# Softmax denominators as a 33rd value column, and scores issued in blocks of three

### What does this kernel compute?

```python
# layer 0
q, k, v = Wq @ x + bq, Wk @ ctx + bk, Wv @ ctx + bv       # 16 heads, d = 16
attn = softmax(q^T k / 4 with mask)                       # 512 x 512 for each head
mean, ex2 = attn @ v, attn @ (v * v)
std  = sqrt(relu(ex2 - mean * mean))
x1   = (masked_instance_norm(x) * std + mean) * mask
# layer 1
q, k, v = Wq1 @ x1 + b, Wk1 @ ctx + b, Wv1 @ ctx + b      # 32, 32 and 256 channels
out  = v @ softmax(q^T k)^T + x1
```

### What does the change do?

The values get a 33rd column of ones, so that the attention matmul gives the denominator as well; the denominators' own rounds, PSUM bank, 0/1 matrix and copies go. A round of attention is now two heads (33 columns each, in tiles that start at columns 0 and 64) for one block of 128 keys, and eight pairs of heads write two PSUM banks in turn. An iteration has 22 blocks in place of 32 steps: three ring jobs in a row (scores, or in two blocks v or v2 first), then one or two rounds of attention, then at most one small job. s2 and t2 become four one-bank jobs each. The biases of v and v2 are added after attention, per channel, and the values are copied out of PSUM by ACT. mean, ex2 and den_dram get two buffers each, and moments and denominators are moved by DMA after each pair of heads (6 DMAs each) in place of after each group of four.

```diff
-STEPS = 2 * HEADS
-GROUP = 4
+STEPS = HALF * KB
+COLS = 2 * D + 1
+BLOCKS = 22
+UNITS = (2, 2, 1, 1, 2, 2, 1, 2, 1, 1, 2, 1, 2, 1, 1, 2, 1, 1, 2, 1, 1, 2)
 AT = {
-    ("q", 0): -69, ("q", 1): -66, ("k", 0): -57, ("k", 1): -44, ("v", 0): -14, ("shift", 0): -10, ("shift", 1): 5,
-    ("k2", 0): 42, ("v2", 0): 46, ("v2", 1): 46, ("q2", 0): 55, ("s2", 0): 59, ("s2", 1): 63, ("t2", 0): 66,
-    ("t2", 1): 67, ("o2", 0): 70, ("o2", 1): 74,
+    ("q", 0): -49, ("q", 1): -47, ("k", 0): -33, ("k", 1): -30, ("shift", 0): -7, ("shift", 1): 1, ("k2", 0): 28,
+    ("q2", 0): 38, ("s2", 0): 40, ("s2", 1): 42, ("s2", 2): 43, ("s2", 3): 44, ("t2", 0): 46, ("t2", 1): 47,
+    ("t2", 2): 48, ("t2", 3): 49, ("o2", 0): 51, ("o2", 1): 52,
+    ("v", 0): -9, ("v2", 0): 32,
...
-for _t in range(STEPS):
-    JOBS += [("st", 0, _t), ("mx", 1, _t)] + FILLERS[_t]
+SCORES = [_job for _t in range(STEPS) for _job in (("st", 0, _t), ("mx", 1, _t))]
+BLOCK_JOBS, _next = [], 0
+for _m in range(BLOCKS):
+    _jobs = [BIG[_m]] if _m in BIG else []
+    _count = RING - len(_jobs)
+    BLOCK_JOBS.append(_jobs + SCORES[_next:_next + _count])
+    _next += _count
+JOBS = [_job for _m in range(BLOCKS) for _job in BLOCK_JOBS[_m] + [FILLERS[_k] for _k in FILLERS if _k == _m]]
...
+_order = [(-1, STEPS - 2), (-1, STEPS - 1)] + [(0, _u) for _u in range(STEPS - 2)]
+ATTEND = [_order[sum(UNITS[:_m]):sum(UNITS[:_m + 1])] for _m in range(BLOCKS)]
...
-        att = ctx.enter_context(nc.psum_tensor("att", [P, T], fp32))
-        den = ctx.enter_context(nc.psum_tensor("den", [P, T], fp32))
+        atts = [ctx.enter_context(nc.psum_tensor(f"att{p}", [P, T], fp32)) for p in range(2)]
...
-            def compact(d, g):
+            def compact(d, p, j):
...
+                for a in range(2):
+                    for m, dst in enumerate((means[p], ex2s[p])):
+                        sp.dma_start(dst[D * j:D * j + D, a, :], raw[j % 2][STRIP * a + D * m:STRIP * a + D * m + D, :])\
+                            .then_inc(moments_in[j % 2].sem, 16)
+                    sp.dma_start(den_dram[p][HALF * a + j:HALF * a + j + 1, :],
+                                 raw[j % 2][STRIP * a + 2 * D:STRIP * a + COLS, :]).then_inc(moments_in[j % 2].sem, 16)
...
-            def attend(d, p, sub, odd):
+            def attend(d, p, u):
+                h, kb = divmod(u, KB)
+                pe.wait_ge(*exp_done.after(d, u + 1))
                 if kb == 0:
...
-                for i in range(GROUP):
-                    head = HALF * (i % 2) + PAIRS * g + i // 2
-                    last = nc.tensor.matmul(att[32 * i:32 * i + 32, :], values[p][:, kb, head, :],
-                                            probs[sub % 2][:, odd, i, :], start=(kb == 0), stop=(kb == KB - 1))
+                for a in range(2):
+                    last = nc.tensor.matmul(atts[h % 2][STRIP * a:STRIP * a + COLS, :], values[p][:, kb, HALF * a + h, :],
+                                            probs[h % 2][:, kb, a, :], start=(kb == 0), stop=(kb == KB - 1))
-            def denominators(d, sub, odd):
...
+                for m in range(BLOCKS):
+                    for kind, off, n in BLOCK_JOBS[m]:
...
+                        if kind == "st":
+                            scores(b, p, n)
+                        elif kind == "mx":
+                            maxima(b, 1 - p, n)
+                        else:
+                            big(b, kind, off, n)
+                    for off, u in ATTEND[m]:
+                        if exists(b + off):
+                            attend(b + off, (p + off) % 2, u)
+                    if m in FILLERS:
+                        kind, off, n = FILLERS[m]
+                        if exists(b + off):
+                            filler(b, kind, off, n)
```

More of the change, by code:

```diff
@@ L50 @@
 RING = 3
+BLOCKS = 22
+UNITS = (2, 2, 1, 1, 2, 2, 1, 2, 1, 1, 2, 1, 2, 1, 1, 2, 1, 1, 2, 1, 1, 2)
+assert len(UNITS) == BLOCKS and sum(UNITS) == STEPS
 AT = {
[3 rows of a table removed]
[L60 to L64, removed]
@@ L74 @@
-JOBS = []
-for _t in range(STEPS):
-    JOBS += [("st", 0, _t), ("mx", 1, _t)] + FILLERS[_t]
[4 rows of a table added]
+    "load q": -52, "load k": -37, "load maskrow 0": -32, "load maskrow 1": -21, "load v": -11, "load x": 22,
+    "load ctx 1": 15, "mask": 24, "x sums 0": 28, "x sums 1": 29, "mean^2": 31, "sqrt": 33, "scale 0": 45,
+    "result": 53,
+    "v^2": -8, "mask x 0": 25, "mask x 1": 25, "mean 0": 30, "mean 1": 30, "var 0": 32, "var 1": 32,
+    "invert": 24, "ex2": 30, "stats": 30, "clamp": 33, "x scale": 34, "x shift": 35, "x mask": 35, "scale 1": 45,
@@ new lines @@
+    "store q": -46, "store k": -29, "stack 0": -28, "stack 1": -20, "shift 0": -6, "shift 1": 2, "pack den": 22,
+    "spread inv": 28,
+}
+BIG = {AT[_kind, 0] % BLOCKS: (_kind, -(AT[_kind, 0] // BLOCKS), 0) for _kind in ("v", "v2")}
+FILLERS = {_when % BLOCKS: (*_job[:1], -(_when // BLOCKS), _job[1]) for _job, _when in AT.items()
+           if isinstance(_job, tuple) and _job[0] not in ("v", "v2")}
+SCORES = [_job for _t in range(STEPS) for _job in (("st", 0, _t), ("mx", 1, _t))]
+BLOCK_JOBS, _next = [], 0
@@ L79 @@
+PAIR_END = {_m: (-_off, _us // KB) for _m in range(BLOCKS) for _off, _us in ATTEND[_m] if _us % KB == KB - 1}
+assert len(PAIR_END) == HALF
 FIRST, LAST = -3, B + 1
@@ L156, in build @@
                    for p in range(2)] for h in range(2)]
-    den_dram = nc.dram_tensor("den_dram", (HEADS, T), fp32, kind="Internal").ap()
+    den_dram = [nc.dram_tensor(f"den_dram{p}", (HEADS, T), fp32, kind="Internal").ap() for p in range(2)]
     inv_dram = nc.dram_tensor("inv_dram", (HEADS, T), fp32, kind="Internal").ap()
@@ L238, in build @@
         shift_in = [Tally(f"shift_in{h}", 32) for h in range(2)]
-        moments_in = [Tally(f"moments_in{n}", 16 * HEADS) for n in range(2)]
-        den_out, den_in = Tally("den_out", 16 * GROUP), Tally("den_in", 16)
+        moments_in = [Tally(f"moments_in{n}", 16 * 6 * HALF // 2) for n in range(2)]
+        den_in = Tally("den_in", 16)
         inv_out, inv_in = Tally("inv_out", 16), Tally("inv_in", 16 * CH)
@@ L356, in pack_denominators @@
[L356 to L367, removed]
+            def compact(d, p, j):
+                sp.wait_ge(*att_copied.after(d, j + 1))
+                if j == 0:
+                    sp.sem_inc(turns, 1)
+                    sp.wait_ge(*x_shifted.after(d - 1, 0))
+                    sp.sem_inc(turns, 1)
+                    sp.wait_ge(*den_in.after(d - 1, 0))
+                for a in range(2):
[4 more added lines that the diff above has]
+                                 raw[j % 2][STRIP * a + 2 * D:STRIP * a + COLS, :]).then_inc(moments_in[j % 2].sem, 16)
@@ L368, in pack_denominators @@
+            def pack_denominators(d, p):
+                for n in range(2):
+                    sp.wait_ge(*moments_in[n].after(d + 1, 0))
+                    sp.sem_inc(turns, 1)
                 sp.wait_ge(*inv_out.after(d, 0))
-                sp.dma_start(dens[:, :], den_dram.rearrange("h (c t) -> (h c) t", t=HEADS * T // P))\
+                sp.dma_start(dens[:, :], den_dram[p].rearrange("h (c t) -> (h c) t", t=HEADS * T // P))\
                     .then_inc(den_in.sem, 16)
@@ L387, in body @@
             def body(b, p):
-                for t in range(STEPS):
+                for m in range(BLOCKS):
+                    if m in PAIR_END:
+                        later, j = PAIR_END[m]
+                        if exists(b - later):
+                            compact(b - later, (p + later) % 2, j)
+                    when = AT["pack den"]
+                    d = due(b, m, when)
+                    if d is not None:
+                        pack_denominators(d, parity(p, when))
+                    d = due(b, m, AT["spread inv"])
+                    if d is not None:
+                        spread_inverses(d)
+                    for half in range(2):
+                        when = AT[f"shift {half}"]
+                        d = due(b, m, when)
+                        if d is not None:
+                            load_shift(d, parity(p, when), half)
                     when = AT["store q"]
-                    d = due(b, t, when)
+                    d = due(b, m, when)
                     if d is not None:
@@ L393, in body @@
                     when = AT["store k"]
-                    d = due(b, t, when)
+                    d = due(b, m, when)
                     if d is not None:
                         store_parts(1, d, parity(p, when))
[L397 to L430, removed]
+                    for half in range(2):
+                        when = AT[f"stack {half}"]
+                        d = due(b, m, when)
+                        if d is not None:
+                            load_stack(d, parity(p, when), half)
             iterations(sp, body)
@@ L459, in project_T, with big @@
                 return last
+            def big(b, kind, off, n):
+                d = b + off
```

(144 more changed lines are left out.)

214 lines of the change are left out of this document (84 added, 130 removed).

### Where does the old version spend its time?

How to read it: one execution, slowest core, us unless ns; L and a number is a source line. 1 busy time by engine, 2 the same in 40 slices (tenths; PEclk the granted TensorE clock), 3 DMA queues, 4 the chain that set the end, 5 groups by cost and what they waited for, 6 DMA issues and landing times.

```text
span 1582.2 us, 22458 instructions
## 1 busy us (share of the span) xinstructions
PE 1408.2 (89%) x7648; PEld 507.9 (32%) x7648; DVE 967.2 (61%) x1146; ACT 836.1 (53%) x1121; POOL 202.8 (13%) x154
## 2 busy tenths in 40 slices
PE   4579999989899899999999899998989989898983
PEld 1223233323333233333333233332323333232331
DVE  4666675756657575664757666575666757575323
ACT  1025655555565555555556555555555555565652
POOL 3000020201111020110201011020111102011101
PEclk8679999999999998999999999999999999999997
DMA  5664636353553635355363545426364551531120
GB/s 163 131 138 117 119 107 133 93 133 86 122 113 116 127 93 132 86 121 114 98 137 90 139 88 121 113 86 139 83 154 83 125 118 61 110 81 45 47 68 14
DMA packets 108400, 167.82 MB, mean 106 GB/s; under 512 B 23904, under 2 KB 29808, under 8 KB 108160
## 3 DMA queue, kind: packets, MB, share of 16 engines
q1 hardware_dynamic: 79360, 114.41, 34.6%
q10 hardware_dynamic: 28928, 51.91, 10.0%
HBM read 105.39 MB, written 44.07 MB: 94 GB/s over the span
## 4 chain that ended last, share of the span: by engine, by line
PE 54%; DMA 11%; SPq 10%; DVE 9%; ACT 7%; issue 6%; ACTq 2%; POOL 0%; DVEq 0%; POOLq 0%
PE den L555 10%; PE att L545 10%; PE ring L515 8%; PE ring L456 7%; PE ring L501 7%; PE ring L449 6%; SPq L352 6%; PE ring L531 5%; DMA shift<-neg_max 4%; DVE row_max L917 4%; SPq L320 3%; ACT probs L600 3%; DMA parts_k<-split 3%; DVE x L960 1%; DMA q_stack<-shift 1%
## 5 line engine op out<-in xcount | busy, mean ns | idle before, releaser
L917 DVE TENSOR_REDUCE row_max<-ring 128x2 f32<-128x1024 f32 x512 | 619.3, 1221 | 182.3 <-PE ring L531 178.7
L600 ACT ACTIVATE probs<-ring 128x1024 f32<-128x1024 f32 x512 | 519.4, 1023 | 391.5 <-PE ring L515 382.6
L515 PE MATMUL ring<-q_stack,k_stack 51*128 51x512 f32 x1024 | 264.0, 512 | 71.4 <-DMA q_stack<-shift 39.2
L545 PE MATMUL att<-probs,values 128*32 128x512 f32 x2048 | 282.6, 625 | 2.3 <-ACT probs L600 1.8
L555 PE MATMUL den<-probs,pick 128*32 128x512 f32 x2048 | 284.4, 628 | 0.2 <-ACT den_rows L708 0.2
L531 PE MATMUL ring<-k_stack,q_stack 49*128 49x512 f32 x1024 | 224.3, 436 | 39.2 <-ACT probs L600 12.1
L515 PEld LDWEIGHTS ring<-q_stack,k_stack 51*128 51x128 f32 x1024 | 98.4, 188 | 443.7 <-issue 229.1
L531 PEld LDWEIGHTS ring<-k_stack,q_stack 49*128 49x128 f32 x1024 | 102.3, 197 | 73.9 <-ACT probs L600 24.5
L501 PE MATMUL ring<-probs2T,values 128*128 128x512 f32 x256 | 116.5, 598 | 3.5 <-issue 3.5
L794 POOL TENSOR_TENSOR xs<-xs,mask_b 128x512 f32<-128x512 f32 x32 | 40.2, 1278 | 592.3 <-ACT mask_b L719 592.3
L449 PE MATMUL ring<-xs,wq_sb 128*128 128x512 f32 x128 | 69.9, 676 | 16.7 <-DMA xs<-x_dram 8.5
(11 more groups left out here) (71 smaller groups left out, 1098.3 us busy)
## 6 DMA issues: line engine op xcount, KB each, us to landing
q_stack<-parts_q SPq DMA_DIRECT2D x192, 128.0 KB, 4.2
k_stack<-parts_k SPq DMA_DIRECT2D x192, 128.0 KB, 6.7
xs<-x_dram ACTq DMA_DIRECT2D x32, 512.0 KB, 3.8
parts_q<-split SPq DMA_DIRECT2D x32, 512.0 KB, 3.8
parts_k<-split SPq DMA_DIRECT2D x32, 512.0 KB, 3.6
ctx_v<-ctx_dram ACTq DMA_DIRECT2D x32, 512.0 KB, 3.5
ctx_k<-ctx_dram ACTq DMA_DIRECT2D x16, 512.0 KB, 5.0
mean<-raw SPq DMA_DIRECT2D x256, 32.0 KB, 2.0
```

The lines of the kernel that those rows point to most:

```text
L515: last = nc.tensor.matmul(ps[:, a, :], k_stack[p][rows, PAIRS * g + pair, kb * P:kb * P + P], q_stack[p][rows, PAIRS * g + pair, :], start ...
L545: last = nc.tensor.matmul(att[32 * i:32 * i + 32, :], values[p][:, kb, head, :], probs[sub % 2][:, odd, i, :], start=(kb == 0), stop=(kb = ...
L600: nc.scalar.activation(probs[sub % 2][:, odd, 2 * pair:2 * pair + 2, :], slot("st", b, t), ACT.Exp, scale=SCALE).then_inc(exp_done.sem, 1)
L917: nc.vector.reduce_max(row_max[:, t // 16, :, t % 16], slot("mx", b + 1, t), axis=AX.X).then_inc(max_done.sem, 1)
```

### What were the times without the change?

| | |
|---|---|
| time, median of 3 runs | 1584.16 us (1583.45 to 1587.83) |
| profiled execution | 1584.07 us, span 1582.2 us |
| busy: PE, DVE, ACT, POOL | 1408.2 (89%), 967.2 (61%), 836.1 (53%), 202.8 (13%) us |
| PE matmuls, weight loads | 7648, 7648 |
| PE busy in 690-790, 790-890, 890-990 us | 93.39, 94.42, 93.14 us, granted clock 0.95, 1.00, 0.95 |
| one DVE maximum (L917), one ACT exp (L600) | 1221, 1023 ns |
| chain that ended last | PE 54%, DMA 11%, SP's queue 10%, DVE 9%, ACT 7% |

### What was predicted before the run?

The prediction took TensorE, busy 89% of the span, to bound the kernel. It summed 1584 + 160 (stalls) - 100 (idle time and clock) to about 1640 us, shaded to 1630 us, range 1545 to 1680.

### What happened to the run time?

Run time went up by 7.1%.

The changed kernel takes 1698.66 us (median; 1696.58 to 1701.38), the kernel before beside it 1585.99 us. The ratio is 1.0712, 95% interval 1.0686 to 1.0738: 113 us slower. The profiled execution has a span of 1699.6 us.

What follows compares the result with a forecast made beforehand.

Steps and rivals of the forecast that it cites:

- The direction: Whole kernel: slower, chance 0.64; faster 0.3; within 0.3% 0.06.
- the mechanism of the stall: Ring: the next block's third score claims a small job's slot, with only two scores in between and attention behind it.
- The stall's price: Small jobs' slots: 0.99 us each for q, k, q2; 0.9 to 1.2 for k2, s2; about 160 us in all.
- I give back 100 us at most: Middle of the kernel: gain from all idle time and clock, with the 39.2 us shift wait mostly gone.
- TensorE's work: Attention: no less to do; 32 rounds per sample before and after, if two wide tiles overlap as four narrow ones.
- the ring theory: Third score of a block: TensorE waits for the preceding small job's slot, 11.65 us per sample in the changed kernel's trace.

### Why was the prediction wrong in size and right in sign?

The prediction said slower, 1630 us with a range of 1545 to 1680; measured were 1698.66 us. The direction and the mechanism of the stall held. One term of the sum failed: what would come back of TensorE's idle time and slow clock.

**The main cause of the loss: small jobs in a ring of three slots, with three scores in a row.** Small jobs are the projections q, k, q2 and k2, layer 1's scores s2, and the like. A small job's slot is needed again by the third score of the next block, after some 0.7 us of TensorE work, while the readers of a q2 job need 1.6 us. In the kernel before, with the same three slots but an attention round in between, scores waited 36.8 us for such readers; in the changed kernel they waited 139.5 us. With the small jobs in a PSUM bank of their own, all engines' orders kept and one attention bank in both kernels, the kernel took 1609.23 us beside 1695.72 us: 86 of the 113 us lost. The Trainium skill, page Perfetto Trace Analysis, section Optimization Strategy, says that the same gap repeated on the engine that should be saturated can mean too little PSUM for the next tile; these runs agree, with 0.90 to 0.94 us repeated behind q, q2 and s2 jobs, and these gaps gone with one more bank for them.

**The stall's price was right.** From the trace of before I took 1.66 us until a q2 slot is free, less 0.67 us for two scores, 0.99 us a job, about 10 us a sample and 160 us in all. (The row of its last reader ends at 693.59 us, so 1.59 and 0.92 us would have been the reading.) Measured: 0.90 us behind q2, 0.91 behind q, 0.94 behind s2, 1.66 behind k2 (two DVE instructions of it), 2.32 behind one of the two k jobs; behind the other a score waited 1.11 us for a maximum instead. That is 10.5 us per sample of the loop. Over the whole kernel the six largest lines sum to 139.5 us, so 160 was some 20 us too much, which by luck made the miss smaller.

**The term that failed: "I give back 100 us at most".** That is 6 us per sample, all that TensorE was idle before (6.1 us per sample of the loop), and the clock was to recover with it. Part of it did go: the wait for the shift, 2.3 us per sample and 39.2 us in all, and 2.8 us of old waits for small jobs, in whose place the new stall stands. But 1.1 us of waits for other scores stayed, and two things took back what had gone. The first is the branch at the end of the loop's body: at one pass 1.9 and 3.4 us of TensorE idle, 2.6 us per sample on average, for which the trace shows no releaser. With the loop written out the changed kernel took 1672.61 us, 26 us less. In the kernel before the wait for the shift lay at the same place, so that I took one wait for all of it; written out, that kernel took 1578.4 us beside 1590.23. The second is TensorE's work, 1.4 us per sample more (86.6 to 88.0). And the clock did not recover: it was 0.97 between 400 and 1300 us in both kernels, for there were new gaps with a slow clock behind them. Behind k2's wait of 1.66 us the granted clock was 0.51 and two attention rounds took 3.34 us, behind the loop's gap 0.50 and 3.63 us, elsewhere 1.00 and 1.91 us, and so behind a k job's wait of 2.32 us. So what came back on balance is 0.8 us per sample in place of 6; over the whole kernel 139.5 - 113, about 27 us, where I had put 100. That, and not the stall, is the miss.

**TensorE's work was judged rightly.** Two heads in wide tiles cost per round what four in narrow tiles did: attention is 540.7 us, attention and denominators before were 567.0 us. Of the 1.4 us per sample that TensorE works longer, a part is scores that start anew after a wait: the one at 754.84 us holds TensorE for 0.42 us, the one at 753.20, without a wait, for 0.34. How the 1.4 us divides, between these and the s2 and t2 jobs that are now four in place of two, was not measured. Dropping the denominators thus saved matmul instructions and no TensorE time that the table shows.

**What the ring theory did not foresee.** I would have mended the kernel by running attention before the third score. With that order alone it took 1678.72 us, 20 us less: the third score hardly waited any more, but the next job in the ring waited for a maximum instead (a maximum takes 1.22 us). Three slots held too little for scores and small jobs in both orders that were run.

**The second attention bank.** The change spent on it the bank that the denominators had left, and that the small jobs lacked. With one bank the changed kernel took 1695.72 us, no slower, and attention waited 3.3 us in all for the copies out of it.

With the small jobs' bank and the written-out loop together the kernel took 1569.13 us (ratio 0.9884, 0.9851 to 0.9917), so the rest of the change (33rd column, wide tiles, biases after attention, copies on ScalarE) costs nothing on balance that these runs resolve. What is left there is TensorE waiting for maxima: 57.9 us in front of v and v2, 37.9 us in front of scores. In the kernel with the own bank alone, one such wait of v2 came while DVE, in its fixed order, stood 2.97 us at a DMA and then did layer 0's statistics. That a later place for this DVE work would take the wait away was not tried.

### What carries over to other kernels?

For every buffer in a ring, put the time until its readers are done (here 1.0 us for an exp, 1.6 us for q2, 2.4 us for k2) beside the producer's own work until the slot comes round again; grouping the producer's jobs shortens the second without touching the first. Spend a PSUM bank where the trace shows a wait for it: without the second attention bank the waits for its copies came to 3.3 us in all, while a score waited 0.9 us or more behind nearly every q, k, q2, k2 and s2 job. When a wait is about to go, do not book its whole length as gain: look for what else lies in the same place (here the branch of the loop), and book the clock only if no other gap is left.

### What did the hardware show that I had not expected?

The branch back of a loop whose body holds two samples costs TensorE a gap of 1.2 to 1.9 and one of 3.4 to 4.3 us, and about 6.7 us a pass with the slow clock behind it (samples of 105.7 beside 99.0 us); written out, the loop's samples take 99.0 us. The Trainium skill, page Runtime: NRT & Kernel Launch, section Instruction fetch mechanics, says that a taken branch to code outside the code that the engine holds waits for a fetch of it; the gaps at the branch, and their absence in the written-out program, agree with that. The fetches show too: the page counts 59 packets on the instruction queue q8 (0.97 MB), that of the written-out kernel 46 (0.75 MB). In the trace of the changed kernel four such packets, of about 1 us each, start at 770.14, 774.66, 778.62 and 785.91 us, around the gaps that end at 777.31 and 781.25 us, and at the other three passes likewise; elsewhere in the loop they start 21 to 40 us apart, and in the written-out kernel never less than 25 us apart between 250 and 1450 us. Which engine's code a packet held the trace does not say, so that TensorE waited for just these is the likely reading and not shown.

Two attention rounds in a row take 1.84 us (773.06 to 774.90 us) and a single one 0.98 us, with 33 of 64 columns of each tile in use: two wide tiles run side by side as four narrow ones did.
